# Keeping the rounded parts of a matrix in memory between two stages of a graph network

## The chip, the cores and the metric

The kernel runs on one core of a Trainium2 chip. The time is the device time of that core in microseconds (us) for one execution with every input in the chip's memory (HBM). The core has TensorE (PE, matrix products), VectorE (DVE), ScalarE (ACT), GpSimd (POOL) and SyncE (SP, which only issues DMAs here). Each engine works through its own list of instructions in order, and they wait for each other on semaphores.

## What is computed

Four graph layers, each followed by a residual and a layer norm, on x of 8 x 1024 x 128 with one 1024 x 1024 adjacency matrix A, in fp32. The reference, cut to its core:

```python
# layer 0: relation
res = si[:, :, None] + sj[:, None, :] + relation[None] * w_r + g_b
agg = einsum('bij,bjd->bid', res, x);  y = agg @ weight + bias
# layer 1: attention
h = x @ w; e = leaky_relu(e_src[:, :, None] + e_dst[:, None, :], 0.2)
alpha = softmax(where(a > 0, e, -inf));  y = einsum('bij,bjo->bio', alpha, h)
# layer 2: Chebyshev, both matrices are A
x1 = einsum('bnf,nw->bwf', x, A);  x2 = 2 * einsum('bnf,nw->bwf', x1, A) - x
y = relu(concat([x, x1, x2, x1, x2]) @ Theta1 + bias)
# layer 3: three propagations, both matrices are A
x1 = A x;  x2 = A x1;  x3 = A x2;  y = sum over k of x_k @ weight[k]
# each layer: x = layernorm(x + y)
```

## The kernel before

A is cut in 8 blocks of 128 columns, and every fp32 product with A is made of three products of rounded parts: a value is its high part (rounded by ScalarE on a copy, type float32r) plus a low part (the rest, by a subtraction of VectorE), and high x high, high x low and low x high are summed in PSUM. The two tiles `at_hi` and `at_lo` (128 x 8192 each) hold the parts of the matrix that is in use. They are filled four times:

- A transposed, at the start. It serves layer 0, is stored to HBM (`transposed_kept`) for layer 3, and stays in place for the squares.
- A itself, after the squares, for layer 2. This filling is what the change is about.
- A transposed again, then its square, for layer 3, both loaded from HBM as finished parts.

The square of A (transposed) is computed ahead, in 16 units (`square(u)`, u = 0 to 15) of 24 products each. Two units need one block of A's columns: POOL loads it (`load_block(jb)`, into `block_in`, one of two buffers), ScalarE rounds it (`block_high`), VectorE subtracts (`block_low`), and the high and low parts lie in `block_hi(jb)`, `block_lo(jb)`. The result of a unit is split too (`square_high`, `square_low`) and stored by POOL (`save_square`, into `square_kept`). Between the squares TensorE does the attention of the first two batches (`attend(t)`, one tile of 128 rows per call; VectorE's `scores`, two passes, and ScalarE's `expo` make the tile). VectorE also has 64 passes `maximum` over a mask, which give each row's maximum of batches 0 to 7 for the softmax: `SQ_MAXIMA[u]` of them after `square_low(u)` and `LAST_MAXIMA` of them at the start of layer 2. The row of shifts of a batch is turned by TensorE (`turn_shift`, placed by `SQ_SHIFT`), copied by ScalarE, written to HBM by SP (`shift_to_row`) and spread over the partitions.

Layer 2 handles two batches at a time, pairs p = 0 to 3. For each pair TensorE transposes x (`cheb_transposes`, 4 units), makes 8 small products (`cheb_first`), then hop 0 (`cheb_row(p, 0, ib)`, ib = 0 to 7, each 24 products of 256 columns and 4 small ones) with 13 attention tiles of the next pair in between (`HOP_TILES`), then hop 1 (8 rows). Row ib of hop 0 reads column block ib of `at_hi` and `at_lo`. So pair 0's hop 0 needs A's blocks one after another:

- SP (blocks 1, 3, 5, 7) and POOL (blocks 0, 2, 4, 6) load raw A into `at_lo_plain`, the same memory as `at_lo`, as soon as square 15 has been computed.
- ScalarE's `plain_high(n)` rounds block n into `at_hi`, VectorE's `plain_low(n)` subtracts into `at_lo`; both stand between their other work at fixed places.
- `cheb_row(0, 0, ib)` waits for `a_lo_done`.

PSUM has a ring of 5 banks (`RING`), taken in a fixed order of units (`unit(...)`). A unit's bank is that of the unit five places before it, and TensorE waits until that one has been read. At the start of the kernel `warm(n)` runs n products on an identity matrix that nobody reads, 12 ahead of batch 0's first transposes and 4 ahead of batch 1's.

POOL's list in the squares: for each u, at odd u `load_block(u // 2 + 2)`, then `save_square(u)`; after u = 5 and u = 12 `roots1` (the roots for layer 1's norms of batch 0 and 1, on which ScalarE's `norm1` and then `cheb_transposes(0)` wait). SP's list there is rows and batches for the attention, and last `shift_to_row(6)`, the four raw loads of A, `shift_to_row(7)`.

Of the kernel before, what the change touches and what calls it, by code (L numbers as in the profile page):

```python
# [5 lines left out]
ALU = mybir.AluOpType  # L6
ACT = mybir.ActivationFunctionType
F32 = mybir.dt.float32
# [12 lines left out]
def gnn_kernel(  # L21
# [37 lines left out]
    at_kept = nc.dram_tensor("transposed_kept", (2, NB, P, N), F32, kind="Internal").ap()  # L59
    sq_kept = nc.dram_tensor("square_kept", (2, NB, P, N), F32, kind="Internal").ap()  # L60
# [3 lines left out]

    at_cols = at_kept.rearrange("k nb p (wb c) -> k wb p nb c", c=P)
# [3 lines left out]
    with ctx:  # L69
# [13 lines left out]
        at_lo_plain, at_lo = (t[:].rearrange("p (n c) -> p n c", n=NB) for t in twice("at_lo", NB * N))  # L83
# [144 lines left out]
        SQ_SHIFT = {3: 3, 5: 4, 11: 5, 15: 6}  # L228
        SQ_MAXIMA = (1, 2, 5, 7, 0, 0, 0, 2, 1, 6, 0, 1, 2, 2, 2, 0)


        LAST_MAXIMA = {0: 1, 1: 1, 2: 1, 3: 1, 4: 1}
# [178 lines left out]
        a_hi_done = sem("a_hi_done")  # L411
        a_lo_done = sem("a_lo_done")
# [24 lines left out]
        def _(sp):  # L437
# [87 lines left out]
            for n in range(1, NB, 2):  # L525
                sp.dma_start(at_lo_plain[:, :, n * P:(n + 1) * P], adj_c[n]).then_inc(plain_in[n], 16)
# [29 lines left out]
        def _(pe):  # L556
# [178 lines left out]
            def cheb_row(p, hop, ib):  # L735
                if p == 0 and hop == 0:
                    pe.wait_ge(a_lo_done, ib + 1)
                b = bank("h", p, hop, ib)
                for jb in range(NB):
                    if ib == 0:  # L740
                        before = place["y", p, jb] if hop == 0 else place["h", p, 0, jb]
                        pe.wait_ge(freed["d"], order[before])
                    for n, (a, lo) in enumerate(((at_hi, 0), (at_hi, 1), (at_lo, 0))):
                        nc.tensor.matmul(ring[:, b, 0:S * D], a[:, jb, ib * P:(ib + 1) * P], z(hop, lo)[:, jb, :],  # L744
                                         start=(jb == 0 and n == 0), stop=False)
                ready(times_w(b, ib, w2[:, hop + 1, :], False), "h", p, hop, ib)
# [73 lines left out]
            for s in range(S):  # L820
                warm(12 if s == 0 else 4)
                transposes_x(0, s)
                if s == 0:
                    pe.wait_ge(w0_in, 48)
                values(0, (s,))
# [121 lines left out]
        def _(act):  # L947
# [104 lines left out]
            def plain_high(n):  # L1052
                act.wait_ge(plain_in[n], 16)
                if n == 0:
                    act.wait_ge(mask_t_made, NB)
                nc.scalar.activation(at_hi[:, :, n * P:(n + 1) * P], at_lo_plain[:, :, n * P:(n + 1) * P],
                                     ACT.Copy).then_inc(a_hi_done, 1)

# [129 lines left out]
            for p in range(PAIRS):  # L1188
# [7 lines left out]
                for ib in range(NB):  # L1196
                    high(p, 0, ib)
                    if p == 0 and ib in (5, 7):
                        plain_high(ib // 7)
# [3 lines left out]
                for ib in range(NB):  # L1203
                    if p == 0 and ib + 2 < NB:
                        plain_high(ib + 2)
                    high(p, 1, ib)
                    if p == 0 and ib == 1:
                        copy_shift(B - 1)
                    if p > 0 and ib == 2:
                        norm2(p - 1, 1)  # L1210
                    if more:
                        for t in HOP_TILES.get(ib + 1, ()):
                            expo(base + t)
# [28 lines left out]
        def _(dve):  # L1242
# [135 lines left out]

            def plain_low(n):
                dve.wait_ge(a_hi_done, n + 1)  # L1380
                sl = (slice(None), slice(None), slice(n * P, (n + 1) * P))
                nc.vector.tensor_tensor(at_lo[sl], at_lo_plain[sl], at_hi[sl].bitcast(F32),  # L1382
                                        ALU.subtract).then_inc(a_lo_done, 1)
# [168 lines left out]
            for p in range(PAIRS):  # L1552
                more = p + 1 < PAIRS
                base = S * NB * (p + 1)
                for ib in range(NB):
                    low(p, 0, ib)
                    if p == 0:
                        for k in range(LAST_MAXIMA.get(ib, 0)):
                            maximum(begun // NB, begun % NB, begun % NB + 1)
                            begun += 1  # L1560
                        if ib in (6, 7):
                            plain_low(ib - 6)
# [6 lines left out]
                for ib in range(NB):  # L1569
                    if p == 0 and ib < 3:  # L1570
                        plain_low(ib + 2)
# [6 lines left out]
                    if p == 0 and 3 <= ib < NB - 2:  # L1578
                        plain_low(ib + 2)
# [40 lines left out]
        def _(pool):  # L1620
# [53 lines left out]

            def load_block(jb):
                pool.dma_start(block_in(jb).rearrange("p (n c) -> p n c", n=NB), adj_c[jb]).then_inc(block_ready[jb % 2], 16)
# [48 lines left out]
            for u in range(2 * NB):  # L1725
                if u % 2 == 1 and u // 2 + 2 < NB:
                    pool.wait_ge(unit_ready, place["sq", u] + 1)
                    load_block(u // 2 + 2)
                save_square(u)
                if u == 5:  # L1730
                    roots1(0)
# [5 lines left out]
            for n in range(0, NB, 2):  # L1737
                pool.dma_start(at_lo_plain[:, :, n * P:(n + 1) * P], adj_c[n]).then_inc(plain_in[n], 16)
# [37 lines left out]
```

## Time and profile before

| | us |
|---|---|
| median of 3 runs | 877.03 (876.57 to 877.14) |
| the profiled execution, its time | 877.4 |
| its span, first to last instruction | 875.6 |
| TensorE busy in it | 851.0 (97%) |
| VectorE, ScalarE, GpSimd busy | 568.9, 294.5, 168.6 |
| mean granted TensorE clock | 0.993 of full |

The time is the span and 1.8 us around it. TensorE is busy for all but 24.6 us of the span, so what it waits for, and at which of its two clock levels it runs, is what a change off TensorE can touch. Layer 0 ends at about 178 us, the squares at 301.5, layer 2 at 639, layer 3 follows.

### The profile page before, as it was taken

Reading aid. Unit: us, or ns where it says so; the run is one execution under the profiler, and the core shown is the slowest. Engines: PE = TensorE matmul, PEld = TensorE weight load, DVE = VectorE, ACT = ScalarE, POOL = GpSimd, SP = SyncE. Lnnn points to the kernel's source line nnn. Section 1 sums busy time; section 2 is a strip of 40 time slices with the busy share of each in tenths; the row PEclk is TensorE's granted clock in tenths of the full one; section 3 lists DMA queues with packets and bytes.
Section 4 is the critical chain, followed back from the end, with each engine's and each line's share of the span. In section 5 each row is a group of like instructions: output and inputs, shape, how many; then the busy total and the mean of one; then the engine's idle time right before and its main releaser. Section 6 shows DMA issues by size and latency. Waiting matters only on the chain.

```text
span 875.6 us, 14982 instructions
## 1 busy us (share of the span) xinstructions
PE 851.0 (97%) x6139; PEld 798.5 (91%) x6139; DVE 568.9 (65%) x1382; ACT 294.5 (34%) x596; POOL 168.6 (19%) x218
## 2 busy tenths in 40 slices
PE   8999999999999889999999999999999999999996
PEld 7999999989888779999999999999998889888885
DVE  4567589999897877967695769561434333424545
ACT  4152625364251534435443544342114223210000
POOL 4134426141132310212021302120110000002222
PEclk9999999999999979999999999999999999999999
DMA  7533323233735362010102000000760000391023
GB/s 262 135 134 121 122 97 122 70 123 126 243 133 188 115 188 73 1 73 1 65 10 73 2 1 2 1 2 1 215 170 1 1 1 1 100 251 34 23 75 96
DMA packets 73555, 75.50 MB, mean 86 GB/s; under 512 B 3376, under 2 KB 63856, under 8 KB 72464
## 3 DMA queue, kind: packets, MB, share of 16 engines
q1 hardware_dynamic: 65984, 51.22, 19.4%
q0 software_dynamic: 6784, 23.21, 7.5%
q8 instruction: 48, 0.79, 0.4%
q10 hardware_dynamic: 720, 0.13, 0.1%
q14 instruction: 19, 0.16, 0.1%
HBM read 50.34 MB, written 24.22 MB: 85 GB/s over the span
## 4 chain that ended last, share of the span: by engine, by line
PE 77%; DVE 15%; ACT 4%; issue 2%; DMA 1%; POOLq 0%; POOL 0%; DVEq 0%; SPq 0%; ACTq 0%
PE ring L744 14%; PE ring L643 11%; PE ring L768 10%; PE ring L805 9%; PE att L694 9%; PE ring L708 7%; DVE r_plain L1336 4%; DVE r_plain L1339 4%; PE ring L714 3%; PE ring L670 2%; PE ring L780 2%; PE ring L652 2%; PE ring L791 2%; PE ring L604 2%; ACT r_plain L1030 1%
## 5 line engine op out<-in xcount | busy, mean ns | idle before, releaser
L744 PE MATMUL ring<-r,at_hi 128*128 128x256 f32 x1024 | 194.0, 290 | 4.3 <-DVE at_lo L1382 4.3
L744 PEld LDWEIGHTS ring<-r,at_hi 128*128 128x128 f32 x1024 | 160.7, 194 | 4.4 <-DVE at_lo L1382 4.4
L744 PE MATMUL ring<-r,at_lo 128*128 128x256 f32 x512 | 145.9, 285 | 0.0
L694 PE MATMUL att<-h_ext_plain,r_plain 128*128 128x129 f32 x1024 | 124.6, 278 | 3.7 <-ACT r_plain L1030 3.4
L694 PEld LDWEIGHTS att<-h_ext_plain,r_plain 128*128 128x128 f32 x1024 | 119.8, 194 | 6.4 <-ACT r_plain L1030 5.8
L1030 ACT ACTIVATE r_plain<-r_plain,e_d 128x1024 f32<-128x1024 f32 x64 | 73.4, 1150 | 115.1 <-DVE r_plain L1339 115.1
L744 PEld LDWEIGHTS ring<-r,at_lo 128*128 128x128 f32 x512 | 98.9, 193 | 0.0
L643 PE MATMUL ring<-r,at_hi 128*128 128x256 f32 x512 | 94.3, 286 | 1.3 <-DVE xq L1298 1.1
L1317 DVE CUSTOM_DVE_ANT_0 unwanted_plain<-r_plain 128x1024 bf16<-128x1024 bf16 x64 | 84.5, 1320 | 1.2
L1631 POOL TENSOR_TENSOR neg_m<-mv,minus_t 128x8 f32<-128x8 f32 x24 | 13.4, 557 | 372.5 <-DVE mv L1366 185.4
L768 PE MATMUL ring<-at_hi,r 128*128 128x512 f32 x256 | 82.2, 395 | 0.4
L1336 DVE SCALAR_TENSOR_TENSOR r_plain<-r_plain,e_d 128x1024 f32<-128x1024 f32 x64 | 81.5, 1274 | 1.4 <-DMA r_plain<-shift_row 1.3
L708 PE MATMUL ring<-at_hi,r 128*128 128x512 f32 x256 | 81.6, 394 | 0.0
L643 PEld LDWEIGHTS ring<-r,at_hi 128*128 128x128 f32 x512 | 79.5, 191 | 2.0 <-DVE xq L1298 1.6
L1339 DVE SCALAR_TENSOR_TENSOR r_plain<-r_plain 128x1024 f32<-128x1024 uint8 x64 | 78.7, 1230 | 2.2
L805 PE MATMUL ring<-r,at_hi 128*128 128x512 f32 x240 | 73.8, 389 | 0.0
L643 PE MATMUL ring<-r,at_lo 128*128 128x256 f32 x256 | 72.4, 283 | 0.0
L1390 DVE TENSOR_TENSOR r<-ring,r 128x256 fp32r<-128x256 f32 x64 | 26.2, 421 | 55.0 <-ACT r L1070 54.5
L768 PEld LDWEIGHTS ring<-at_hi,r 128*128 128x128 f32 x256 | 48.0, 188 | 10.8 <-DVE r L1413 1.0
L1417 DVE TENSOR_TENSOR h_ext<-ring,h_ext 128x512 fp32r<-128x512 f32 x16 | 11.1, 692 | 71.7 <-ACT h_ext L1091 71.7
L708 PEld LDWEIGHTS ring<-at_hi,r 128*128 128x128 f32 x256 | 48.1, 188 | 10.1
L714 PE MATMUL ring<-w,r_plain 128*128 128x128 f32 x384 | 55.0, 276 | 0.5 <-ACT r_plain L1062 0.5
(152 smaller groups left out, 1459.7 us busy)
## 6 DMA issues: line engine op xcount, KB each, us to landing
r_plain<-shift_row SPq DMA_DIRECT2D x8, 1024.0 KB, 5.2
square_kept<-r POOLq DMA_DIRECT2D x32, 256.0 KB, 3.0
r_plain<-in_adj_dram SPq DMA_DIRECT2D x8, 512.0 KB, 9.0
transposed_kept<-at_hi POOLq DMA_DIRECT2D x8, 512.0 KB, 3.9
transposed_kept<-at_lo POOLq DMA_DIRECT2D x8, 512.0 KB, 4.6
r_plain<-dst_row SPq DMA_DIRECT2D x8, 512.0 KB, 3.9
r_plain<-in_adj_dram POOLq DMA_DIRECT2D x8, 512.0 KB, 4.6
at_hi<-transposed_kept SPq DMA_DIRECT2D x8, 512.0 KB, 6.1
```

Of the source, the lines that this page charges most:

```text
L643: nc.tensor.matmul(ring[:, b, 0:S * D], a[:, jb, ib * P:(ib + 1) * P], v[:, jb, :, :].rearrange("p s d -> p (s d)"), start=(jb == 0 and n ...
L694: last = nc.tensor.matmul(att[:, k0, k * (D + 1):(k + 1) * (D + 1)], pt(g)[:, (b0 + k) * P:(b0 + k + 1) * P], h_ext[:, b % S, jb, :], star ...
L708: last = nc.tensor.matmul(ring[:, b, :], w[:, kb, :], m[:, kb, half * HALF:(half + 1) * HALF], start=(kb == 0 and n == 0), stop=(kb == NB ...
L714: last = nc.tensor.matmul(ring[:, b, s * D:(s + 1) * D], x_t[:, ib, s, :], w, start=start, stop=(start or s == S - 1))
L744: nc.tensor.matmul(ring[:, b, 0:S * D], a[:, jb, ib * P:(ib + 1) * P], z(hop, lo)[:, jb, :], start=(jb == 0 and n == 0), stop=False)
L768: last = nc.tensor.matmul(ring[:, b, :], x_split(lo)[:, jb, s, :], a[:, jb, half * HALF:(half + 1) * HALF], start=(jb == 0 and n == 0), st ...
L805: last = nc.tensor.matmul(ring[:, b, :], a[:, jb, ib * P:(ib + 1) * P], zq(q, lo)[:, jb, :, :].rearrange("p s d -> p (s d)"), start=(jb == ...
L1030: nc.scalar.activation(pt(g), pt(g), ACT.Exp, bias=e_d2[:, b, jb:jb + 1]).then_inc(exp_done, 1)
L1317: nc.vector.tensor_tensor_reduce(unwanted, mask_n[:, ib, :], dst_bc(b % S), 1.0, 3 * FAR, ALU.add, ALU.max, top[:, ib:ib + 1]).then_inc(st ...
L1336: nc.vector.scalar_tensor_tensor(out=pt(g), in0=shift_bc(b % S, 0), scalar=e_d8[:, b, jb:jb + 1], in1=shift_bc(b % S, 1), op0=ALU.add, op1 ...
L1339: nc.vector.scalar_tensor_tensor(out=pt(g), in0=mask_t[:, jb, :], scalar=FAR, in1=pt(g), op0=ALU.mult, op1=ALU.add).then_inc(masked, 1)
L1390: nc.vector.tensor_tensor(z(k, 1)[:, ib, :], ring[:, u % RING, 0:S * D], z(k, 0)[:, ib, :].bitcast(F32), ALU.subtract).then_inc(freed["d"], 1)
```

## The change

The two parts that are made of each block of A for the squares are also stored to HBM, into a new tensor `plain_kept`, by POOL (`save_plain(jb)`, two stores of 512 KB for each of 8 blocks). After square 15 both parts are loaded from there straight into `at_hi` (POOL, 8 loads) and `at_lo` (SP, 8 loads). `plain_high`, `plain_low`, the raw loads and their semaphores go. A block buffer is loaded anew only when its store has landed. Row ib of pair 0's hop 0 waits for the two loads of block ib. Three of the five maxima of layer 2's start move into the squares, and within the squares their places change; the turns of shift rows 5 and 6 come one and two units earlier. `warm(12)` and `warm(4)` become `warm(6)` and nothing.

```diff
+    plain_kept = nc.dram_tensor("plain_kept", (2, NB, P, N), F32, kind="Internal").ap()
+    plain_cols = plain_kept.rearrange("k nb p (n c) -> k nb p n c", c=P)
...
-        SQ_SHIFT = {3: 3, 5: 4, 11: 5, 15: 6}
-        SQ_MAXIMA = (1, 2, 5, 7, 0, 0, 0, 2, 1, 6, 0, 1, 2, 2, 2, 0)
-        LAST_MAXIMA = {0: 1, 1: 1, 2: 1, 3: 1, 4: 1}
+        SQ_SHIFT = {3: 3, 5: 4, 10: 5, 13: 6}
+        SQ_MAXIMA = (1, 2, 5, 7, 0, 0, 0, 2, 3, 7, 0, 3, 1, 2, 1, 0)
+        LAST_MAXIMA = {0: 1, 2: 1}
...
# SP
-            for n in range(1, NB, 2):
-                sp.dma_start(at_lo_plain[:, :, n * P:(n + 1) * P], adj_c[n]).then_inc(plain_in[n], 16)
+            for n in range(NB):
+                sp.wait_ge(plain_saved[n % 2], 32 * (n // 2 + 1))
+                sp.dma_start(at_lo[:, :, n * P:(n + 1) * P].bitcast(F32), plain_cols[1, n]).then_inc(plain_lo_in[n], 16)
...
# TensorE
-                    pe.wait_ge(a_lo_done, ib + 1)
+                    pe.wait_ge(plain_in[ib], 16)
+                    pe.wait_ge(plain_lo_in[ib], 16)
...
-                warm(12 if s == 0 else 4)
+                if s == 0:
+                    warm(6)
...
# ScalarE: plain_high(n) and its calls go
-                nc.scalar.activation(at_hi[:, :, n * P:(n + 1) * P], at_lo_plain[:, :, n * P:(n + 1) * P],
-                                     ACT.Copy).then_inc(a_hi_done, 1)
...
# VectorE: plain_low(n) and its calls go
-                nc.vector.tensor_tensor(at_lo[sl], at_lo_plain[sl], at_hi[sl].bitcast(F32),
-                                        ALU.subtract).then_inc(a_lo_done, 1)
...
# GpSimd
+            def save_plain(jb):
+                pool.wait_ge(block_lo_done, jb + 1)
+                pool.dma_start(plain_kept[0, jb], block_hi(jb).bitcast(F32)).then_inc(plain_saved[jb % 2], 16)
+                pool.dma_start(plain_kept[1, jb], block_lo(jb).bitcast(F32)).then_inc(plain_saved[jb % 2], 16)
             def load_block(jb):
+                if jb >= 2:
+                    pool.wait_ge(plain_saved[jb % 2], 32 * (jb // 2))
...
+                if u == 0:
+                    save_plain(0)
                 save_square(u)
+                if u % 2 == 0 and u // 2 + 1 < NB:
+                    save_plain(u // 2 + 1)
...
-            for n in range(0, NB, 2):
-                pool.dma_start(at_lo_plain[:, :, n * P:(n + 1) * P], adj_c[n]).then_inc(plain_in[n], 16)
+            pool.wait_ge(mask_t_made, NB)
+            for n in range(NB):
+                pool.wait_ge(plain_saved[n % 2], 32 * (n // 2 + 1))
+                pool.dma_start(at_hi[:, :, n * P:(n + 1) * P].bitcast(F32), plain_cols[0, n]).then_inc(plain_in[n], 16)
```

## Rows read from the trace of the kernel before

**Rows 1.** Waits of PE: engine, line, releaser: us in total, times, longest.
```profile
PE ring L744 <- DVE at_lo L1382: 4.3, 1, 4.3
...
PE ring L724 <- DVE r L1376: 2.7, 1, 2.7
```

**Rows 2.** Timeline of PE, pair 0: start, us, engine, line, operation, count, idle before.
```profile
301.51 1.47 PE L724 MATMUL ring<-ident,xq 128*128 128x128 f32 x12
305.72 0.66 PE L724 MATMUL ring<-ident,xq 128*128 128x128 f32 x4 [2.74 <-DVE r L1376]
...
321.29 0.80 PE L744 MATMUL ring<-r,at_hi 128*128 128x256 f32 x2 [4.25 <-DVE at_lo L1382]
...
326.58 0.75 PE L714 MATMUL ring<-w,r_plain 128*128 128x128 f32 x4
...
380.69 0.61 PE L714 MATMUL ring<-w,r_plain 128*128 128x128 f32 x4
```

**Rows 3.** Busy by stretches: us, PE, PEld, DVE, ACT, POOL, PEclk, DMA share, GB/s.
```profile
308.00:310.00 2.00, 2.00 (x12) 2.00 (x12) 0.00 (x0) 0.00 (x0) 1.98 (x4) 0.55 1.03 307
...
322.00:324.00 2.00, 2.00 (x11) 2.00 (x11) 1.97 (x3) 0.00 (x0) 0.00 (x0) 0.50 0.00 0
```

**Rows 4.** Timeline of PE, the same stage of pair 1.
```profile
404.38 1.91 PE L724 MATMUL ring<-ident,xq 128*128 128x128 f32 x16
...
418.43 0.61 PE L714 MATMUL ring<-w,r_plain 128*128 128x128 f32 x4
...
469.12 0.61 PE L714 MATMUL ring<-w,r_plain 128*128 128x128 f32 x4
```

**Rows 5.** Line 1382, by tile: ns min/median/max, first and last start.
```profile
L1382 DVE TENSOR_TENSOR at_lo<-at_lo_plain,at_hi x8: 1214/1216/1226, 320.0 to 368.0; 128x1024 fp32r<-128x1024 f32 x8
```

**Rows 6.** Line 1738, POOL's raw loads: time from issue to landing.
```profile
DMA to landing us min/median/max: 8.5/9.8/11.5
```

**Rows 7.** Timeline of POOL after the squares.
```profile
307.21 3.59 POOL L1738 DMA_DIRECT2D at_lo_plain<-in_adj_dram  x4 [0.18 <-issue]
```

**Rows 8.** DMA queues, 305 to 309 us: packets, MB, share (only queue q1).
```profile
q1 hardware_dynamic: 2360, 1.19, 104.7%
```

**Rows 9.** DMA queues, 309 to 312 us.
```profile
q1 hardware_dynamic: 1332, 0.67, 77.2%
q0 software_dynamic: 115, 0.40, 34.4%
```

**Rows 10.** DMA queues, 233 to 240 us.
```profile
q0 software_dynamic: 287, 0.98, 40.1%
```

**Rows 11.** Timeline of DVE, end of the squares.
```profile
302.45 1.22 DVE L1317 CUSTOM_DVE_ANT_0 unwanted_plain<-r_plain 128x1024 bf16<-128x1024 bf16 x1
...
304.98 0.69 DVE L1376 TENSOR_TENSOR r<-ring,r 128x512 fp32r<-128x512 f32 x1
```

**Rows 12.** Line 1672, POOL's stores of the transposed matrix.
```profile
L1672 POOL DMA_DIRECT2D transposed_kept<-at_hi x8: 531/608/722, 51.2 to 110.6; - x8
```

**Rows 13.** The chain that ended last: start, us, engine, tile, line; square 12.
```profile
279.76 5.50 PE ring L708 x24
```

**Rows 14.** Timeline of ACT, block 4 of the squares.
```profile
239.97 1.05 ACT L1043 ACTIVATE r<-r_plain 128x1024 fp32r<-128x1024 f32 x1
```

**Rows 15.** Timeline of DVE, block 7 of the squares.
```profile
286.92 1.23 DVE L1371 TENSOR_TENSOR r<-r_plain,r 128x1024 fp32r<-128x1024 f32 x1 [0.18 <-ACT r L1043]
```

**Rows 16.** Timeline of PE at the start.
```profile
1.57 5.05 PE L574 MATMUL att<-ident 128*128 128x128 f32 x24 [1.57 <-POOL ident L1696]
...
10.37 1.05 PE L574 MATMUL att<-ident 128*128 128x128 f32 x8
```

**Rows 17.** Timeline of POOL at the start.
```profile
8.74 0.54 POOL L1705 DMA_DIRECT2D g_i<-in_L_gnn_g_w_dram  x1
```

**Rows 18.** Line 1705: time from issue to landing.
```profile
DMA to landing us min/median/max: 7.2/7.2/7.2
```

**Rows 19.** Timeline of DVE at the start.
```profile
16.53 0.60 DVE L1282 SCALAR_TENSOR_TENSOR mix<-ring,g_i,ident 128x128 f32<-128x128 f32 x2
```

More of the change, by code:

```diff
@@ L82, in gnn_kernel @@
         at_hi = sb("at_hi", [P, NB, N], F32R)
-        at_lo_plain, at_lo = (t[:].rearrange("p (n c) -> p n c", n=NB) for t in twice("at_lo", NB * N))
+        at_lo = twice("at_lo", NB * N)[1][:].rearrange("p (n c) -> p n c", n=NB)
         xq = [sb(f"xq{q}", [P, NB, Q4, D]) for q in range(QUADS)]
@@ L410, in gnn_kernel @@
         plain_in = [sem(f"plain_in{n}") for n in range(NB)]
-        a_hi_done = sem("a_hi_done")
-        a_lo_done = sem("a_lo_done")
+        plain_lo_in = [sem(f"plain_lo_in{n}") for n in range(NB)]
+        plain_saved = [sem(f"plain_saved{k}") for k in range(2)]
         z_hi_done = sem("z_hi_done")
@@ L1050, in square_high @@
                                      ACT.Copy).then_inc(sq_hi_done, 1)
[L1052 to L1055, printed above, removed]
-                nc.scalar.activation(at_hi[:, :, n * P:(n + 1) * P], at_lo_plain[:, :, n * P:(n + 1) * P],
-                                     ACT.Copy).then_inc(a_hi_done, 1)
             def copy_t(kind, p, t):
@@ L1197, in _ @@
                     high(p, 0, ib)
-                    if p == 0 and ib in (5, 7):
-                        plain_high(ib // 7)
                 if more:
@@ L1203, in _ @@
                 for ib in range(NB):
-                    if p == 0 and ib + 2 < NB:
-                        plain_high(ib + 2)
                     high(p, 1, ib)
@@ L1377, in square_low @@
                                         square_out(u, 0).bitcast(F32), ALU.subtract).then_inc(freed["d"], 1)
-            def plain_low(n):
-                dve.wait_ge(a_hi_done, n + 1)
-                sl = (slice(None), slice(None), slice(n * P, (n + 1) * P))
-                nc.vector.tensor_tensor(at_lo[sl], at_lo_plain[sl], at_hi[sl].bitcast(F32),
-                                        ALU.subtract).then_inc(a_lo_done, 1)
             def low(p, k, ib):
@@ L1560, in _ @@
                             begun += 1
-                        if ib in (6, 7):
-                            plain_low(ib - 6)
                 if more:
@@ L1569, in _ @@
                 for ib in range(NB):
-                    if p == 0 and ib < 3:
-                        plain_low(ib + 2)
                     if more and ib == 3:
@@ L1577, in _ @@
                     low(p, 1, ib)
-                    if p == 0 and 3 <= ib < NB - 2:
-                        plain_low(ib + 2)
                     if more and ib == 4:
```

## The prediction

> **What bounds the kernel now.** The page first: TensorE is busy for 851.0 of 875.6 us, so only its idle time and its slow time are to be had. Its waits come next: of 24.6 us, two single waits make 7.0 us, 2.7 and 4.3 [rows 1], and both lie between the squares and layer 2. TensorE's timeline shows their places: the fourth group of transposes waits until 305.72 for a ring bank, and row 0 of pair 0's hop 0 starts at 321.29, after 4.25 us for the low part of block 0 [rows 2]. The busy view by stretches shows a second cost behind each: TensorE goes on at a granted clock of 0.55 and 0.50, that is at the 1.2 GHz level instead of 2.4 [rows 3].
>
> What the stage ought to take is seen in pair 1, which does the same without a change of matrix. From the first transpose to the small products that end hop 1's first row it takes 469.12 - 404.38 = 64.74 us [rows 4]; pair 0 takes 380.69 - 301.51 = 79.18 [rows 2]. The excess, 14.4 us, is all that this change can win in the stage. It is made of the two waits (7.0), slow clock behind them, and short waits for attention tiles, which VectorE and ScalarE bring late because eight `plain_low` of 1.22 us each [rows 5] and eight `plain_high` stand among them. Behind this stage all is products, and a time won there is kept.
>
> **Part 1: rounding goes, loads double.** Eight passes of VectorE (9.8 us) and eight of ScalarE leave the stage. Pair 1 shows what hop 0 takes without them: from the end of its row 0 to that of hop 1's row 0, 469.12 - 418.43 = 50.69 us [rows 4]; pair 0 takes 380.69 - 326.58 = 54.11 [rows 2]. So 3.4 us of waits in hop 0 go; some 0.4 us of slow clock stays if row 0 is slow again, which leaves 3.0.
>
> What then releases row 0 is a transfer. 8.4 MB have to come in place of 4.2. At 300 GB/s, the rate of 305 to 309 us [rows 8], that is 28 us, which is no bound for the later rows: hop 0 takes 50. The first block is another matter. SP can issue the low parts from 301.5 us on. POOL comes to the high parts only behind the store of square 15, as before, when its first raw load was issued at 307.21 [rows 7] and took 8.5 us to land, the least of the four [rows 6]: at 315.7. Between 305 and 309 us nothing of POOL's queue q0 moved, though the store of square 15 was issued there: q1, SP's, had it all [rows 8]. From 309 to 312 us q0 moved 0.40 MB beside q1's 0.67 [rows 9], 0.13 MB per us; from 233 to 240 us, also beside q1, 0.98 MB in 7 us, 0.14 [rows 10]. Before, q1 ran dry at about 312 us, since it had 2.1 MB; now it has 4.2 and goes on to about 320. So q0 has to bring the store of square 15 and the high part of block 0, 1.05 MB, at 0.13 to 0.14 from 309 on: 309 + 7.8 = 316.8, and with 1.2 us for the end of a transfer 318.0. The bounds are 314.1 and 320.6 (rivals 1 and 2).
>
> TensorE is ready before. In pair 1 there are 418.43 - 2.87 - 404.38 = 11.2 us from the first transpose to row 0 (2.87: the 24 products of a row at full clock, as 50.69 us of pair 1 hold them), so row 0 could start at 312.7 here. It would stand idle for 5.3 us, and the clock falls as it did after 4.25: row 0 then took 326.58 - 321.29 = 5.29 us [rows 2]. Row 0 ends at 318.0 + 5.3 = 323.3, hop 1's first row at 323.3 + 50.7 + 0.4 = 374.4, against 380.69: **6.3 us won**. The high parts behind it follow at one per 4 us at worst, where a row with its two tiles takes 2.87 + 0.45 + 3.6 = 6.9: no row after the first waits.
>
> At this place a rule of the Trainium skill speaks for more. "DMA: Bandwidth & Descriptors", section "Queues, rings and completion order", says that a DMA engine goes round between the queues that have work, one packet of each at a time. With the packets that the profile counts from 309 to 312 us (0.5 KB on q1, 3.5 KB on q0), q0 would have most of the bandwidth; the row gives it 37%, and none in the 4 us before, so the sum goes by the rows. By the rule alone block 0 would be there at about 314, which is rival 1.
>
> **Part 2: the ring and the moved maxima.** The wait of 2.74 us was for `square_low(15)`, started at 304.98 [rows 11]: `turn_shift(6)` behind square 15 put its bank five places ahead of the fourth transposes. With the turn two units earlier they take the bank of square 14, and square 15's goes to `cheb_first(0)`, some 3.6 us later. One maximum fewer ahead of `square_low(14)`, and one fewer ahead of `square_low(15)`, bring these 1.2 us each nearer, at 1.22 us a pass [rows 11]. So this wait and its slow clock go; but what they win (ready at 312.7 and not at 317.0) is spent waiting for block 0. It counts only if the load comes earlier. What is late next is ScalarE's `norm1(1)`: its roots stand on POOL behind `save_plain(7)` now, 1.2 us of issue, and `square_high(14)` behind it. I price that at nothing, since it too ends before block 0 lands. On VectorE the three maxima that came in (3.7 us) fill idle time of units 8 to 11; `block_low(7)` started at 286.92 [rows 15] and is needed when square 14 starts, 279.76 + 2 x 5.46 = 290.7 [rows 13]. With three maxima in unit 11 in place of one it starts at about 288.4 and ends at 289.6. That covers it by 1.1 us; without the cover it would be a wait of TensorE, one for one.
>
> **Part 3: sixteen stores in the squares.** Each is 0.6 us of POOL [rows 12], 1.2 us per block, and 1.05 MB on q0. POOL waits for `block_low`, and behind it stand the next `load_block`, `save_square` and `roots1`; squares' stores are awaited only two units later. Blocks have one to two units to spare, except where q1 is busy too: from 227 to 240 us it spreads rows, and block 4 comes behind 1.05 MB more. At 0.14 MB per us that is 7.5 us later at most, at q1's end less: some 243 where ScalarE took it at 239.97 [rows 14]. VectorE takes it up at 246.1 anyway. The spread itself may lose some bandwidth. I take 0.2 us lost; the ends are 0 and the price of rival 3.
>
> **Part 4: idle products.** The first 24 instructions of `warm` take 5.05 us from 1.57 on, at 0.21 us each; the later eight have a pace of 0.11 [rows 16]: the low level, then the high. Fewer of them free up to 2.5 and 0.9 us, for as far as x is there. But VectorE's `mixes` at 16.53 us [rows 19] needs a load issued at 8.74 that lands 7.2 us later [rows 17, 18], at 15.9, and the ring holds the transposes of A behind it. So the gain ends at 0.6 us. The loss: the first products stay at the low level for longer, at worst another 4 us of work at half pace, 2 us more, of which about 2 are covered by the same wait. I take a gain of 0.3, ends 0.6 and -2.
>
> **Sum.** 6.3 + 0.3 - 0.2 = 6.4 us. Against the profiled execution's 877.4 that makes 871.0; the median, 877.03, is 0.4 lower, so 870.6.
>
> **Rivals.**
> 1. POOL's first load isn't held up: block 0 lands at 314.1 (q0 and q1 from 309 us on with the larger part for q0, 1.05 MB at 0.31 MB per us, and 1.7 us for the end). The wait is 1.4 us, too short for the clock: products of the start that come behind short waits still have the pace of 0.11 us [rows 16]. Row 0 ends at 317.0, hop 1's first row at 367.7, 13.0 us won: 864.0. For it: q0 moved alone from 312 on. Against it: rows 8 to 10.
> 2. SP's queue goes first altogether. 4.2 MB from 303 at 0.3 end at 317, then 1.05 MB at 0.3: with the end of the transfer about 320.6. Row 0 is ready 0.7 us before the old time, 3.7 us are won: 873.2. For it: rows 8. Against it: rows 9, 10.
> 3. Slower: the stores push the blocks behind the squares. It costs from the point where a block lands more than 2.6 us later than now, the distance from `block_low(7)`'s end, 288.1 [rows 15], to 290.7. Were q0 as slow as 0.135 throughout, 1.05 MB ahead of block 7 would cost 7.8 us; TensorE would wait 5.2 us ahead of square 14 and lose 2.4 by the clock (5.29 - 2.87). Block 6 likewise ahead of square 12: 15.2 us in all, 870.6 + 15.2 = 885.8. Against it: q1 has nothing to do in the late squares, and q0 alone moves its 1.05 MB in some 3.5 us at 0.3 MB per us.
> 4. It doesn't do what it says: hop 0 stays late, because tiles and not `plain_low` set it, and small waits in the squares eat the rest: 876.5. Against it: pair 1.
>
> **How the numbers follow.** Forecast 0.55, rival 1 0.18, rival 2 0.13, rival 3 0.06, rival 4 0.04, and 0.04 for a cold start that costs 2 us on top of rival 2. The forecast's own span is 868.5 to 872.5. The range takes in rivals 1 and 2 with the start's ends: 863.5 to 874.8. A difference under 0.2% (1.8 us) can't be told from none. Faster 0.87, same 0.07, slower 0.06.
>
> **What would show it.** TensorE's waits: row 0 (line 744 now) released by a DMA of `at_hi`, not by VectorE, at 316 to 319.5 us, with a granted clock near 0.5 behind it; no wait for `square_low(15)`; no wait of over 0.5 us in hop 0; pair 0's stage down from 79.2 to about 73 us. In the queues, q1 busy to about 320. In the squares no wait of TensorE over 0.6 us, and `block_low(7)` ended by 290.7. A wait ahead of squares 8 to 14, a first transpose of A later than now, or block 0 landing before 315 or after 321 would prove me wrong.

## The result and the profile after

| | before | after |
|---|---|---|
| median of 4 runs, us | 877.03 | 865.61 |
| lowest to highest | 876.57 to 877.14 | 864.37 to 868.83 |
| profiled execution, its time | 877.4 | 868.83 |
| its span | 875.6 | 866.8 |
| TensorE busy in it | 851.0 | 848.0 |

The ratio is 0.9876, with a 95% interval of 0.9853 to 0.9900. The forecast was 870.6 with a range of 863.5 to 874.8: sign and range hold, and the kernel is 5.0 us faster than forecast. The profiled execution happens to be the slowest of the four; what sets it apart comes below (experiments 5 and 6).

TensorE's waits first (engine, line, releaser: us in total, times, longest). Line 748 is `cheb_row`, line 697 `attend`.

```profile
PE ring L748 <- DMA at_hi<-plain_kept: 3.1, 1, 3.1
...
PE att L697 <- ACT r_plain L1035: 1.6, 4, 0.9
```

Both waits of [rows 1] are gone, and one of 3.1 us has come in: row 0 now waits for a DMA, not for VectorE. The timeline of TensorE in pair 0 (start, us, engine, line, operation, count, idle before):

```profile
301.69 1.91 PE L727 MATMUL ring<-ident,xq 128*128 128x128 f32 x16
...
310.93 1.95 PE L697 MATMUL att<-h_ext_plain,r_plain 128*128 128x129 f32 x16
315.94 0.79 PE L748 MATMUL ring<-r,at_hi 128*128 128x256 f32 x2 [3.06 <-DMA at_hi<-plain_kept]
...
321.23 0.89 PE L717 MATMUL ring<-w,r_plain 128*128 128x128 f32 x4
...
371.92 0.61 PE L717 MATMUL ring<-w,r_plain 128*128 128x128 f32 x4
```

Set beside [rows 2], all 16 transposes run in one piece, row 0 starts at 315.94 and not at 321.29, and hop 1's first row ends at 371.92. The stage takes 371.92 - 301.69 = 70.23 us, where it took 79.18: 8.95 won. The stage begins 301.69 - 301.51 = 0.18 later than before, so 8.95 - 0.18 = 8.77 of the 8.8 us between the spans are had at its end. The 0.18 says little about the start and the squares: in the traces of experiments 5 to 10, which have the same squares, the stage begins between 300.58 and 301.19. The stretches around row 0 (columns as in [rows 3]):

```profile
312.00:314.00 2.00, 0.88 (x8) 0.69 (x7) 1.34 (x5) 0.00 (x0) 2.00 (x3) 1.00 1.08 295
314.00:316.00 2.00, 0.06 (x1) 0.06 (x1) 1.97 (x3) 0.00 (x0) 0.25 (x1) 0.75 1.08 297
316.00:318.00 2.00, 2.00 (x9) 2.00 (x10) 1.97 (x3) 1.15 (x1) 0.00 (x0) 0.50 1.05 294
...
322.00:324.00 2.00, 2.00 (x21) 2.00 (x20) 1.97 (x3) 1.49 (x3) 0.00 (x0) 1.00 1.05 291
```

The granted clock (seventh column) is 1.00 ahead of the wait and 0.50 behind it, so row 0 takes 321.23 - 315.94 = 5.29 us, as in [rows 2]. Last the queues: first 305 to 309 us, then 309 to 312, then 317 to 319 (packets, MB, share of 16 engines).

```profile
q1 hardware_dynamic: 2426, 1.23, 117.6%
...
q1 hardware_dynamic: 831, 0.42, 56.4%
q0 software_dynamic: 176, 0.59, 55.2%
...
q0 software_dynamic: 141, 0.52, 87.1%
q1 hardware_dynamic: 139, 0.07, 15.4%
```

From 305 to 309 q0 moves nothing, as in [rows 8], though POOL issued the store of square 15 at 305.64 and its first load at 306.71:

```profile
305.64 1.07 POOL L1672 DMA_DIRECT2D square_kept<-r  x2 [3.25 <-DVE r L1370]
306.71 0.92 POOL L1734 DMA_DIRECT2D at_hi<-plain_kept  x1
```

Its first packet comes after 309.5. From there to 313 us q0 moves 0.82 MB in 232 packets beside 686 of q1, 0.23 MB per us against the 0.13 of [rows 9]:

```profile
q0 software_dynamic: 232, 0.82, 69.6%
q1 hardware_dynamic: 686, 0.34, 40.3%
```

From 315 to 327 us both queues move the same number of packets, those of q0 of 3.7 KB (0.52 MB / 141), those of q1 of 0.5 KB.

### The profile page after: what moved, and what is told of

Its sections match the earlier page's. It is cut to its first block, busy times and chain, and to the rows that moved or that the text cites. A ratio compares the mean times of both kernels' runs of the same rounds, so it can differ in the third digit from the quotient of the medians.

```text
span 866.8 us, 14954 instructions
## 1 busy us (share of the span) xinstructions
PE 848.0 (98%) x6119; PEld 796.0 (92%) x6119; DVE 560.0 (65%) x1374; ACT 287.4 (33%) x588; POOL 180.0 (21%) x238
## 4 chain that ended last, share of the span: by engine, by line
PE 77%; DVE 15%; ACT 4%; DMA 2%; issue 1%; POOL 1%; POOLq 0%; SPq 0%; DVEq 0%; ACTq 0%
PE ring L748 16%; PE ring L646 11%; PE ring L772 10%; PE ring L809 9%; PE att L697 9%; PE ring L717 3%; DVE r_plain L1330 3%; DVE r_plain L1333 3%; PE ring L711 3%; DVE unwanted_plain L1311 2%; PE ring L607 2%; PE ring L673 2%; PE ring L784 2%; PE ring L655 2%; PE ring L795 2%
## 5 line engine op out<-in xcount | busy, mean ns | idle before, releaser
L697 PE MATMUL att<-h_ext_plain,r_plain 128*128 128x129 f32 x1024 | 122.2, 276 | 1.9 <-ACT r_plain L1035 1.6
```

Of the source, the lines that this page charges most:

```text
L697: last = nc.tensor.matmul(att[:, k0, k * (D + 1):(k + 1) * (D + 1)], pt(g)[:, (b0 + k) * P:(b0 + k + 1) * P], h_ext[:, b % S, jb, :], star ...
```

## Experiments

All are variants of one of the two kernels and compute the whole reference. The kernel before, run beside them on the same chips, had medians of 876.97, 876.83 and 877.26 us. Each variant's median comes with its lowest and highest time.

**1. The places alone.** The kernel before with the new places of maxima and turns.

```diff
-        SQ_SHIFT = {3: 3, 5: 4, 11: 5, 15: 6}
-        SQ_MAXIMA = (1, 2, 5, 7, 0, 0, 0, 2, 1, 6, 0, 1, 2, 2, 2, 0)
-        LAST_MAXIMA = {0: 1, 1: 1, 2: 1, 3: 1, 4: 1}
+        SQ_SHIFT = {3: 3, 5: 4, 10: 5, 13: 6}
+        SQ_MAXIMA = (1, 2, 5, 7, 0, 0, 0, 2, 3, 7, 0, 3, 1, 2, 1, 0)
+        LAST_MAXIMA = {0: 1, 2: 1}
```

> The kernel before with only the maxima and the turns of shift rows at their new places. Theory (the first wait belongs to the ring and the second to block 0): the wait of 2.7 us for square_low(15) goes, with the slow clock behind it, and row 0 of pair 0 could start at about 313; but the raw load of block 0 still lands at about 315.7, ScalarE and VectorE then need some 2.3 us, so row 0 starts at about 318.3 in place of 321.3: 3 us less, 874.0 us. Rival (the moved maxima are worth nothing of themselves): 876.5 to 877.5. Rival (they carry most of the gain of 11.4 us): under 870.

Measured 874.29 us (872.60 to 875.59), ratio 0.9964 [0.9951, 0.9978]: 2.7 won. The ring wait is gone, but row 0 (here line 744) waits longer for VectorE's rounding:

```profile
318.45 0.80 PE L744 MATMUL ring<-r,at_hi 128*128 128x256 f32 x2 [5.84 <-DVE at_lo L1382]
```

TensorE was ready at 318.45 - 5.84 = 312.61, where it had been at 321.29 - 4.25 = 317.04 [rows 2]: 4.4 us freed, of which 5.84 - 4.25 = 1.6 are waited away again at row 0. (VectorE's rounding itself stands behind ScalarE's, and that behind the raw load of block 0, which lands 9.8 us after its issue at 305.61.) The 874.0 expected is met.

**2. The loads with the old places.** The changed kernel with the three old lines of experiment 1.

> The changed kernel with the maxima and turns back at their old places. Theory: PE waits for square_low(15) again, about 2.7 us at 303 to 306 us, the clock falls, row 0 is held by the maxima that VectorE has among its low parts until about 319, in place of 315.9: 3 to 5 us more than the changed kernel, 869 to 870.5 us. Rival (row 0 hangs on the load alone, so places make no difference): 865.6.

Measured 871.51 us (870.28 to 871.97), ratio 0.9934 [0.9922, 0.9946]: the loads alone (with the stores and the start) win 5.5, and putting the old places back costs 5.9. That is 1 us above the 869 to 870.5 expected. TensorE's timeline, three of its rows, and one of VectorE's:

```profile
305.89 0.66 PE L727 MATMUL ring<-ident,xq 128*128 128x128 f32 x4 [3.30 <-DVE r L1370]
...
315.32 0.48 PE L748 MATMUL ring<-r,at_hi 128*128 128x256 f32 x2
...
322.66 1.60 PE L697 MATMUL att<-h_ext_plain,r_plain 128*128 128x129 f32 x12 [2.51 <-ACT r_plain L1035]
```

```profile
318.89 1.27 DVE L1330 SCALAR_TENSOR_TENSOR r_plain<-r_plain,e_d 128x1024 f32<-128x1024 f32 x1
```

Here the ring wait is back, as expected. But the clock doesn't fall behind it in this execution, and row 0 isn't held until 319: it starts without a wait, as early as in the changed kernel and at full clock. The loss lies further on, where two waits appear: 1.01 us inside row 0 for VectorE's low parts and 2.51 for an attention tile, because VectorE has five maxima between its low parts and begins the tile's scores at 318.89, against 314.00 in the changed kernel. That is a second use of the moved places: they clear VectorE for the tiles. The two parts win 2.7 and 5.5 alone and 11.4 together, by the medians; by the ratios 3.2, 5.8 and 10.9. So 3.2 or 1.9 us lie beyond the sum, and three intervals of 1.1 to 2.1 us to either side don't clear that from nothing. That one obstacle hides part of the other is seen in experiment 1's trace, where 1.6 of the freed 4.4 us are waited again; how much in all isn't settled.

**3 and 4. The stores alone.** The kernel before, with `save_plain` and the guard of the block buffers, the stored parts unused. Experiment 4 has the roots ahead of the stores.

```diff
 # experiment 3
+                if u % 2 == 0 and u // 2 + 1 < NB:
+                    save_plain(u // 2 + 1)
                 if u == 5:
                     roots1(0)
                 if u == 12:
                     roots1(1)
 # experiment 4: the first two lines stand behind roots1(1)
```

> The kernel before with the sixteen stores of the parts added in the squares, though nothing reads them. Theory: they cost 0 to 0.5 us in the squares, and nothing behind: 877.0 to 877.5 us. Rival (the stores push the blocks behind the squares): waits of PE ahead of squares 8 to 14, 880 or more.

> The kernel before with the stores of the plain matrix' parts (not used later), as measured at +1.2 us, but GpSimd does the roots of unit 12 ahead of the issue of block 7's stores instead of behind them. All is computed. Theory A: the 1.2 us came mostly from these roots: norm1(1) of ScalarE began 2.6 us later, square_high(14) behind it too, and the ring wait of row 0's stage grew from 2.74 to 3.29 us. Then the ring wait is back at 2.7 us and the time at 877.2 to 877.8. Theory B: the cost is spread over the squares (bandwidth, ports) or sits at the start of the program: 878.0 to 878.6, with the ring wait at 2.7 all the same.

Experiment 3: 878.35 us (876.86 to 878.64, 11 runs), ratio 1.0012 [1.0004, 1.0021]; by the ratio 1.1 us lost, where I had expected 0 to 0.5. Experiment 4: 877.55 (875.49 to 878.01, 11 runs), ratio 1.0003 [0.9994, 1.0012]. ScalarE's `norm1(1)` in experiment 3:

```profile
295.78 3.20 ACT L1039 ACTIVATE xq<-xq,nm,rs 128x128 f32<-128x128 f32 x8 [3.75 <-POOLq L1640]
```

Before it began at 293.20. The two stores of block 7 stand ahead of its roots on POOL, `square_high(14)` stands behind it on ScalarE, and the ring wait grew from 2.74 to 3.3 us; with the roots first it is 2.7 again. No square waited for a block in either. The sizes agree with theory A of experiment 4, though the two intervals overlap, so the split between the roots and the rest isn't settled. The traces lose 0.55 us by the longer ring wait in experiment 3 and 0.00 in experiment 4; the stage begins 0.65 and 0.54 us later than before, which is no more than what traces of one set of squares differ by.

**5. The old idle products.** The changed kernel with `warm(12 if s == 0 else 4)`.

> The changed kernel with 12 and 4 idle products at the start, as before. Theory (what the fewer ones free is eaten by the slower clock and by VectorE's wait for its small loads): first row of layer 0 at 20.0 us against 19.85, the time 0.0 to 0.4 us more than the changed kernel's. Rival (the clock would be better off with more of them): 1 us or more less.

Measured 866.05 us (864.89 to 867.45), ratio 0.9876 [0.9862, 0.9889]: no difference from the changed kernel that can be measured. The expected order of the starts wasn't there: layer 0's first row begins at 19.55 us in this trace, 0.3 earlier than in the changed kernel's (19.85) and not at 20.0. The trace also holds the wait for block 0 a second time, 2.95 us long, and the fall of the clock behind it (0.50 from 316 to 318 us, 0.74 from 318 to 320). This time row 0 takes 319.72 - 315.24 = 4.48 us, since part of it is fast again:

```profile
315.24 0.51 PE L748 MATMUL ring<-r,at_hi 128*128 128x256 f32 x2 [2.95 <-DMA at_hi<-plain_kept]
...
319.72 0.61 PE L717 MATMUL ring<-w,r_plain 128*128 128x128 f32 x4
```

**6. The wait filled.** The changed kernel, with 14 idle products ahead of row 0, in its own bank.

```diff
                 if p == 0 and hop == 0:
-                    pe.wait_ge(plain_in[ib], 16)
                     pe.wait_ge(plain_lo_in[ib], 16)
                 b = bank("h", p, hop, ib)
+                if p == 0 and hop == 0:
+                    if ib == 0:
+                        for k in range(14):
+                            nc.tensor.matmul(ring[:, b, 0:P], ident[:], ident[:], start=True, stop=True)
+                    pe.wait_ge(plain_in[ib], 16)
```

> The changed kernel with 14 idle products on an identity matrix ahead of pair 0's row 0, in the bank that the row then overwrites, so that TensorE works through most of its wait of 3.1 us for block 0. Theory (row 0 takes 5.3 us and not 2.9 because of the wait ahead of it): the clock stays at its upper level, row 0 takes 2.9 us, 2.4 us less than the runs in which the clock falls and as much as those in which it doesn't: 864.0 to 865.0 us with a spread under 1 us. Rival (row 0 is slow for another reason, such as the loads that run beside it): row 0 still takes 5.3 us, and the time and its spread of 4.5 us are as in the changed kernel or up to 1 us more.

Measured 865.43 us (865.06 to 865.88, 4 runs), ratio 0.9869 [0.9856, 0.9883]. Its timeline:

```profile
312.23 3.29 PE L745 MATMUL ring<-ident 128*128 128x128 f32 x28
315.27 0.48 PE L752 MATMUL ring<-r,at_hi 128*128 128x256 f32 x2
...
318.22 0.61 PE L717 MATMUL ring<-w,r_plain 128*128 128x128 f32 x4
```

Row 0 takes 318.22 - 315.27 = 2.95 us, not 5.29: the slow row comes from TensorE's idle time ahead of it and not from the data. It hardly moves the median, which stays 0.4 above the 864.0 to 865.0 expected: block 0 lands 8.8 us after its issue at 306.21, at 315.0, and the idle products run on to 315.27. But it says why the changed kernel spreads: its four runs are 868.83, 866.23, 864.98 and 864.37 us at mean clocks of 0.995, 0.996, 0.998 and 0.998. The fall behind this wait costs its trace 5.29 - 2.95 = 2.3 us; filled, the spread is 0.8 us instead of 4.5. That the other runs of the changed kernel had a shorter fall or none at this place is inferred from their clocks, since they have no trace; and what the rest of the 4.5 us is, isn't shown.

**7. High block 0 on SP's queue.** The changed kernel; SP issues the high part of block 0 ahead of its low parts.

```diff
+            sp.wait_ge(mask_t_made, NB)
             for n in range(NB):
                 sp.wait_ge(plain_saved[n % 2], 32 * (n // 2 + 1))
+                if n == 0:
+                    sp.dma_start(at_hi[:, :, 0:P].bitcast(F32), plain_cols[0, 0]).then_inc(plain_in[0], 16)
...
-            for n in range(NB):
+            for n in range(1, NB):
                 pool.wait_ge(plain_saved[n % 2], 32 * (n // 2 + 1))
```

> The changed kernel, but SP issues the high part of block 0 itself, ahead of its low parts; POOL issues the other seven. Theory (row 0 waits because the high part comes behind the store of square 15 on POOL's queue, which moves nothing while SP's queue starts): the high part lands at about 307, row 0 starts at 312.9 without a wait, the clock stays at its upper level, 862.0 to 863.0 us in every run, and the spread of 4.5 us between runs shrinks to under 1. Rival (bandwidth as such is short): row 0 still waits 2 us or more for the low part or the store of square 15.

Measured 864.33 us (863.98 to 864.98), ratio 0.9857 [0.9842, 0.9872]. TensorE:

```profile
312.11 0.48 PE L751 MATMUL ring<-r,at_hi 128*128 128x256 f32 x2
...
317.09 2.05 PE L700 MATMUL att<-h_ext_plain,r_plain 128*128 128x129 f32 x16 [1.41 <-ACT r_plain L1038]
```

Row 0 waits no more, but of its 3.06 us 1.41 are waited again at the next tile, which is where the 862 to 863 expected went. VectorE shows why:

```profile
311.98 1.42 DVE L1381 TENSOR_TENSOR r<-ring,r 128x256 fp32r<-128x256 f32 x4 [0.99 <-DMA square_kept<-r]
313.32 1.27 DVE L1333 SCALAR_TENSOR_TENSOR r_plain<-r_plain,e_d 128x1024 f32<-128x1024 f32 x1
```

The low parts of `cheb_first` go into the buffer from which square 15 is stored; the store sits on q0, and the scores of the tile stand behind them. (The changed kernel has the same wait, 1.14 us ahead of 312.66, but there block 0 comes later still.)

**8. SP's other low parts held.** The changed kernel; SP issues low blocks 1 to 7 only when high block 0 has landed, to leave q0 the engines.

```diff
             for n in range(NB):
+                if n == 1:
+                    sp.wait_ge(plain_in[0], 16)
                 sp.wait_ge(plain_saved[n % 2], 32 * (n // 2 + 1))
```

> The changed kernel, but SP issues its low blocks 1 to 7 only once the high part of block 0 has landed. Theory (POOL's queue moves nothing from 305 to 309 us because SP's queue is full of work): POOL's queue starts at about 307, the store of square 15 and block 0 need 3.5 us at 0.3 MB per us, block 0 lands at about 312 and row 0 starts at 312.9, 862.5 to 863.5 us. Rival (the pause belongs to POOL's own issue, some 3 us from issue to first byte whatever SP does): block 0 lands at about 314 to 315, row 0 there, 863.5 to 865.5 us.

Measured 871.20 us (870.65 to 872.22), ratio 0.9936 [0.9924, 0.9949]: no theory had it. Row 0 starts at 311.79 without a wait, then comes row 1, with the queues of 317 to 319 us below it:

```profile
326.66 0.76 PE L750 MATMUL ring<-r,at_hi 128*128 128x256 f32 x2 [6.46 <-issue]
...
q0 software_dynamic: 138, 0.51, 87.8%
q1 hardware_dynamic: 139, 0.07, 16.3%
```

SP issues low block 1 when high block 0 has landed, and it needs 16.0 us to land:

```profile
310.56 0.52 SPq L531 DMA_DIRECT2D at_lo<-plain_kept  x1
...
at_lo<-plain_kept SPq DMA_DIRECT2D x1, 512.0 KB, 16.0
```

For the first 5 of them q1 moves nothing to speak of (4 packets up to 315.5, beside 396 of q0). Then it goes packet for packet, 0.035 MB per us, until q0 has done its blocks at about 323, and only then at 0.3. In the changed kernel low block 1 is issued at about 302.5 and lands 6.2 us later, before q0 wakes. What the hold gives q0 it takes from q1.

**9 and 10. Block 0 alone on SP's queue.** SP loads block 0, high then low; POOL loads the other seven, each high then low. In experiment 10 SP also stores square 15, between the two.

```diff
 # SP, experiment 9
-            for n in range(NB):
-                sp.wait_ge(plain_saved[n % 2], 32 * (n // 2 + 1))
-                sp.dma_start(at_lo[:, :, n * P:(n + 1) * P].bitcast(F32), plain_cols[1, n]).then_inc(plain_lo_in[n], 16)
...
+            sp.dma_start(at_hi[:, :, 0:P].bitcast(F32), plain_cols[0, 0]).then_inc(plain_in[0], 16)
+            sp.dma_start(at_lo[:, :, 0:P].bitcast(F32), plain_cols[1, 0]).then_inc(plain_lo_in[0], 16)
 # GpSimd
+            for n in range(1, NB):
+                pool.dma_start(at_hi[:, :, n * P:(n + 1) * P].bitcast(F32), plain_cols[0, n]).then_inc(plain_in[n], 16)
+                pool.dma_start(at_lo[:, :, n * P:(n + 1) * P].bitcast(F32), plain_cols[1, n]).then_inc(plain_lo_in[n], 16)
...
 # experiment 10, SP, between the high and the low part of block 0
+            for k in range(2):
+                sp.dma_start(sq_kept[k, NB - 1, :, HALF:2 * HALF],
+                             square_out(2 * NB - 1, k).bitcast(F32)).then_inc(sq_last, 16)
 # experiment 10, GpSimd, in the loop of the squares
-                save_square(u)
+                if u < 2 * NB - 1:
+                    save_square(u)
```

> The changed kernel, but SyncE's queue q1 loads block 0 alone (high, then low part); GpSimd's q0 loads the other seven blocks, each high and then low, behind the store of square 15. All is computed. Question: does q0 move nothing from 305 to 309 us because q1 still has a backlog? If it does, q1 is empty at about 307 us (1.05 MB from 303.5 at 0.3 MB per us) instead of moving 4.2 MB, the store of square 15 lands at about 309.5 and VectorE's last low parts no longer wait for it, so the wait of 1.4 us for ScalarE's exponentials that the version with the high block 0 on SyncE's queue had falls to 0.5 or less: 863.3 to 863.9 us. The rival: q0's pause is its own latency behind an issue (some 3 us, whatever q1 does): then the store lands at about 311 as there and the time is 864.3. A loss would come if block 1 on q0, issued at 307 to 308.7, landed behind 321: 2 to 4 us more.

> As the version in which SyncE's queue loads block 0 alone, but SyncE also stores square 15, between the high and the low part of block 0. All is computed. The store is then through at about 308.5 us by either theory of q0's pause, VectorE's last low parts come about 1 us earlier than with the store on q0, and the time is 863.0 to 863.8. If it is no better than 864.3, the wait for the exponentials of row 0's first tile is not caused by the store, but by what VectorE has to do ahead of them.

Experiment 9: 862.94 us (862.74 to 863.05), ratio 0.9838 [0.9824, 0.9851], the best of all: 2.7 under the changed kernel, and a little better than the 863.3 to 863.9 expected. Its VectorE no longer waits for the store, and the tile behind row 0 comes nearly on time:

```profile
310.02 1.74 DVE L1379 TENSOR_TENSOR r<-ring,r 128x256 fp32r<-128x256 f32 x5
...
315.45 2.05 PE L698 MATMUL att<-h_ext_plain,r_plain 128*128 128x129 f32 x16 [0.33 <-ACT r_plain L1036]
```

On the question of q0's pause, the time from the issue of square 15's store to q0's first packet, read in steps of a tenth to half a microsecond:

| trace | issue | q0's first packet | pause | q1 meanwhile |
|---|---|---|---|---|
| experiment 8 | 304.80 | 305.9 | 1.1 | runs empty at 305.2 |
| experiment 9 | 304.56 | 306.7 | 2.1 | runs empty just then |
| kernel before | 305.96 | 309.0 | 3.0 | full |
| experiment 7 | 305.12 | 309.0 | 3.9 | full |
| changed kernel | 305.64 | 309.5 | 3.9 | full |

Rows of these traces: POOL's issue in experiment 8, q0 there from 305.9 to 306.0, and VectorE in the kernel before.

```profile
304.80 1.07 POOL L1674 DMA_DIRECT2D square_kept<-r  x2 [3.25 <-DVE r L1372]
...
q0 software_dynamic: 12, 0.05, 124.4%
...
310.80 0.42 DVE L1390 TENSOR_TENSOR r<-ring,r 128x256 fp32r<-128x256 f32 x1 [5.13 <-ACT r L1070]
```

So q0's own part is at most 1.1 us, and the rest of the pause goes with q1's backlog: the theory holds, and the rival of some 3 us whatever q1 does is refuted by experiment 8. VectorE's work isn't what holds q0 either: in the kernel before it stands idle for the 5.13 us up to 310.80, and the pause is 3.0 us all the same. Nor does it take an empty q1 to end the pause, since in three traces q0 begins while q1 still has work. What sets its length there no view shows.

Experiment 10: 881.40 us (880.39 to 881.86), ratio 1.0047 [1.0033, 1.0061], slower than before the change, where I expected 863.0 to 863.8. TensorE, and POOL and SP from 301 us on:

```profile
329.59 0.77 PE L755 MATMUL ring<-r,at_hi 128*128 128x256 f32 x2 [17.21 <-issue]
```

```profile
301.89 0.92 POOL L1744 DMA_DIRECT2D at_hi<-plain_kept  x1
...
304.88 0.82 SPq L533 DMA_DIRECT2D square_kept<-r  x2
305.74 0.69 SPq L535 DMA_DIRECT2D at_lo<-plain_kept  x1
```

The store of square 15 had been what kept POOL from issuing its loads before 305. Without it POOL began at 301.89, q0 was under way when SP's low block 0 was issued at 305.74, and that block got one small packet for each large one (about 140 of each in every 2 us from 315 to 327): it took 23.8 us to land. The edit took away an unseen guard of order, and my expectation did not ask what stands behind a moved step.

## Why the prediction was right, and where not

**What bounds, and what the stage is worth: right.** The excess of 14.4 us over pair 1 was the right quantity; 8.95 of it are gone, 5.5 are left, and nothing of note was won or lost outside.

**Row 0 released by a DMA, behind a wait with a clock fall: right in kind, wrong in size.** The step that failed is the rate of q0: "q0 has to bring the store of square 15 and the high part of block 0, 1.05 MB, at 0.13 to 0.14 from 309 on", hence 318.0. The pause was there as [rows 8] said, and lasted to 309.5. But then q0 moved 0.82 MB up to 313 and 0.23 in the next microsecond, so the 1.05 MB were through at about 314: 4.5 us where I had 7.8. The end of the transfer, for which I had put 1.2 us without a row, was 1.9: block 0 landed at 306.71 + 9.19 = 315.9, as the chain that ended last has it, and row 0 started at 315.94, 2.06 us earlier than in the sum.

```profile
306.71 9.19 DMA at_hi<-plain_kept
```

This is the one point at which I weighed the Trainium skill's rule ("DMA: Bandwidth & Descriptors", section "Queues, rings and completion order": one packet from each queue in turn) against rows and went by the rows. In the traces after, the counts agree with that rule from 315 us on (141 packets beside 139), and not before it (232 beside 686 from 309.5 to 313, which is the stretch that decided). Nor was [rows 9], 115 beside 1332, an average over a start: q0 moved packets in every quarter of a microsecond from 309.0 on, at the fewest 4 beside 156. [Rows 10] mixes stretches too, from 32 beside 33 to 40 beside 308 in a microsecond. Why the two queues share so unevenly in some stretches and evenly in others no run shows; the error was to carry the rate of one stretch over to another. Rival 1, with most of the bandwidth for q0, was nearer in kind and had the landing 1.8 us too early (314.1), since it let q0 start at 309 with 0.31 MB per us, and it started at 309.5 with 0.23.

**The clock: right in the profiled run, a matter of chance in others.** I took the fall behind the wait for certain: 5.3 us for row 0, measured 5.29. But the waiting time had shrunk from 5.3 to 3.06 us, and waits of about 3 us go either way here: 2.74 [rows 2, 3] and again in experiment 4, 2.95 (experiment 5), 3.06 and 3.29 (experiment 3, 0.50 from 308 to 310 us) with a fall behind them, 3.30 in experiment 2 without one (1.00 from 306 to 312 us). Three of the four runs were 2.6 to 4.5 us below the profiled one.

**Hop 0: right, and better by 0.4.** Between the ends of the two rows 371.92 - 321.23 = 50.69 us, exactly pair 1's; the 0.4 of slow clock that I added behind row 0 wasn't there.

So the profiled execution is 868.83 where the sum gave 871.0: 2.06 from the block and 0.4 from the hop, less 0.28 ahead of the stage (0.18 lost, where 0.3 - 0.2 = 0.1 won was forecast). The median lies another 3.2 below it, and the forecast of the median was 5.0 too high. The clock can be 2.3 of these 3.2 (row 0 slow or fast) and the place at which the stage begins some 0.5 (301.69 here, 301.19 in experiment 6); both are read from other kernels' traces. That the block was only 2.1 us off is in part luck: the rate by itself was 3.3 us off, and the later end of the pause (0.5) and the longer end of the transfer (0.7) took 1.2 of it back.

**The ring and the maxima: half right.** The wait went, and the time freed was spent waiting for block 0, as said (TensorE ready at 315.94 - 3.06 = 312.88, forecast 312.7). But the sum gave the part no value of its own ("It counts only if the load comes earlier"), and the load did come earlier: putting the old places back costs 5.9 us (experiment 2), part of it for tiles that come late because VectorE is at maxima, of which part 2 had nothing. `block_low(7)` ended at 288.14 + 1.22 = 289.4, where I had 289.6, and no square waited:

```profile
288.14 1.22 DVE L1365 TENSOR_TENSOR r<-r_plain,r 128x1024 fp32r<-128x1024 f32 x1
```

**The stores: priced at the wrong place.** I said 0.2 us, spread over the squares, and priced the late `norm1(1)` at nothing because block 0 would cover it. In the changed kernel that holds (row 0 waits anyway, and first transposes come 0.18 later than before). Uncovered, in experiment 3, the stores cost 1.1 by the ratio. With the roots first the loss of 0.3 can't be told from nothing, nor quite from 1.1.

**The start: not to be told from nothing.** 0.3 taken; layer 0's first row begins 0.17 earlier (19.85 for 20.02), but with the old idle products back it begins earlier still (19.55, experiment 5), so the 0.17 isn't theirs. The loss that I feared is visible: sixteen of the first real products (and the eight transposes before them) run at half the pace of the later sixteen. It is the pace that shows it, since the column of the granted clock reads 1.00 there:

```profile
7.37 3.80 PE L607 MATMUL ring<-w,r_plain 128*128 128x130 f32 x16 [0.87 <-ACT r_plain L959]
...
13.04 2.05 PE L607 MATMUL ring<-w,r_plain 128*128 128x130 f32 x16 [0.92 <-ACT r_plain L959]
```

**Rivals.** Rival 2 (SP first altogether), 3 (blocks pushed) and 4 (tiles set hop 0) did not occur. Experiment 10 shows the mirror image of rival 2 as a real danger: a low block 0 that stands beside q0's packets costs 17 us. Of the signs named, q1 was busy to about 335 us and not 320, and the stage took 70.2 us and not 73; no tile of hop 0 waited.

## What to carry to other kernels

When two obstacles follow each other on one path, price them together: here 2.7 and 5.5 us alone were 11.4 together by the medians, and the first alone moved 1.6 of its 4.4 us to the next wait. When several queues load what is needed in order, put the first block needed alone on a queue of its own and let the other queue bring the rest in the order of need; and ask of each DMA that you move which later issues it had been holding back. Don't carry a queue's rate from one stretch to another: beside a busy q1, q0 moved 0.13, 0.23 and 0.25 MB per us in three stretches of 2 to 3.5 us. Read it in short steps, look when the first packet comes and what the other queue has to do, and put a range on it.

## What the runs showed that I had not expected

- From 315 to 327 us the queues share by packets and not by bytes: about 140 of each per 2 us, which gives q0 (3.7 KB) 0.25 MB per us and q1 (0.5 KB) 0.035. q1 alone moves 0.3. From 309.5 to 313 the counts are far from equal (232 beside 686).
- q0's first packet comes 1.1 us behind its issue with q1 empty, and 3.0 to 3.9 us with q1 full. The same holds the other way: in experiment 8 a load on q1 waits some 5 us beside a busy q0.
- SP needs 28.88 us to issue its eight loads while its queue is starved (the row below), and what stands behind them, the last shift row, is issued at 330.81. No wait of TensorE names it here.
- A wait of TensorE of about 3 us (2.74 to 3.30) is followed by a fall of the granted clock in five traces and not in a sixth (experiment 2), and the slow time behind it differs (row 0 took 5.29 and 4.48 us).

```profile
301.88 28.88 SPq L529 DMA_DIRECT2D at_lo<-plain_kept  x8
```
